# A graph network's edge loop: the first layer split into two-part float32 products, and gather indices copied for four chunks at once

## The chip, the cores and the metric

The kernel runs on one core of a Trainium2 chip. The metric is the device time of one execution in microseconds, the median of three runs. A separate, profiled execution gives the trace.

## What is computed

Two graph layers on 12,500 nodes with 64 features and 200,000 edges, each followed by a residual sum and a layer norm. The first layer, cut to what the edge loop computes:

```
def mlp2(x, w1, b1, w2, b2):
    return relu(x @ w1 + b1) @ w2 + b2

wk = mlp2(edge_features, k_w1, k_b1, k_w2, k_b2)      # 64 -> 64 -> 128, per edge
wv = mlp2(edge_features, v_w1, v_b1, v_w2, v_b2)
k = tensor_product(x[edge_dst], edge_sh, wk, Cqk)      # sum over 64 features and 9 harmonics
v = tensor_product(x[edge_dst], edge_sh, wv, Cv)
attn = einsum('ehd,ehd->eh', q[edge_src], k)           # 8 heads of 16
alpha = softmax of attn over the edges of one edge_src
upd = segment_sum(v * alpha, edge_src)
```

Then `out = x @ W_self + upd @ W_out`, a normalisation over the nodes, the layer norm, a second layer (the mean of the edge features per node, three dense layers) and another layer norm. Edges come sorted by the node over which the softmax and the sums run.

## The kernel before

Three parts run one after the other: a preparation (tables of `q`, weights split into two parts, ranks of the edges), the loop over the edges, and two last stages over the nodes (merging sums, then the dense layers). Each part is a block in which every engine has its own list of instructions; semaphores set the order between engines, and within an engine the list is worked through in order.

The loop takes the edges in 392 chunks of 512 edges, four tiles of 128. It is written as a software pipeline: step `t` has the tensor products of chunk `t`, the inputs of chunk `c = t + 1`, and the sums of chunk `b = t - 6`. Eight steps are unrolled into one turn of a hardware loop.

For a product in nearly full float32, the kernel splits both operands into a high part (the value rounded to the type float32r) and a low part (the rest), and adds three products: high by high, high by low, low by high. The tensor products (L814 to L817) and the second layer of the edge networks (L826 to L829) are made like this. The first layer of the edge networks (L796) is one plain float32 product of 512 columns; the trace shows two records for it.

By engine, one step is:

- SP issues the transfers: the harmonics broadcast over 64 partitions (`harmonics`, two chunks ahead), the edge features for a pair of chunks (`features`, an even chunk and the odd one after it in the two halves of the partitions), the ranks, the masks, and the store of the sums.
- GpSimd gathers the node rows (`gx`, L520) and the `q` rows (`gq`, L525) of chunk `t + 3`, four indirect transfers each, into one of four slots. Ahead of them it waits until the slot is free (`x_full`, `wkq_done`), copies the chunk's eight index columns from `idx_all` to `idxs` (L516), and waits for that copy (`idx_made`). Every fourth step it fetches one more row (L539).
- TensorE: `turned_x(c)` turns the gathered rows into PSUM (L786), `hidden(c)` is the first layer (L796), then `tensor_products(t)` (56 products), for an odd `c` the turning of the pair's features (`turned_features`, L802), the first half of `sums(b)` (L844), the second layer `edge_weights(c)`, and the second half of `sums(b)`. Once in four steps two small transposes follow, in different steps (scores L868, maxima L872).
- VectorE: `products(c)` multiplies the turned rows by the harmonics (`z`, L674), `weigh(b)`, `query_weights(t)`, `hidden_rest(c)` (the low part of the hidden layer, L695), `z_rest(c)` (low parts of `z`, L699 and L708), `keys_and_values(t)`, `scores(t)` (L727), and once in four steps two scans for the segment maxima (L737, L739) and the two operations `below` and `mg`.
- ACT: weights and evictions (L554, L561), the high parts of `z` (L569), the hidden layer's ReLU (L575) and its high part (`hidhi`, L590), for an odd `c` the turned features (L584), the copies of the sums (L598), the segment matrix (L614, L619), and in some steps the counting of rows (L644, L650).

The waits around the first layer on TensorE are those of the feature transfer (`e_in`), of the ReLU that frees the PSUM bank (`hid_done`) and of the copy of the turned features (`et_done`):

```
mm(hbank, w1[:, c.r % 2, :], e2[:, s, :], start=True, stop=True).then_inc(h_full, 1)
```

Of the kernel before, what the change touches and what calls it, by code (L numbers as in the profile page):

```python
# [5 lines left out]
fp32 = mybir.dt.float32  # L6
# [7 lines left out]
P = 128  # L14
# [86 lines left out]
def gnn_kernel(nc, xg, xT, idx, dnow, dbefore, dlast, shT, eT, Wq, Ctp, W1, b1, Wk2, Wv2, b2, Wout, Wself, gamma_beta,  # L101
# [9 lines left out]
    with ctx:  # L111
# [7 lines left out]
        chi = sb("chi", [P, ST, KV], f32r)  # L119
        clo = sb("clo", [P, ST, KV], f32r)  # L120
        w1 = sb("w1", [P, 2, P])
        b1c = sb("b1c", [P, 1])
        w2hi = sb("w2hi", [P, KV], f32r)
        w2lo = sb("w2lo", [P, KV], f32r)
        b2hl = sb("b2hl", [P, KV], f32r)
        ones = sb("ones", [P, P], f32r)
# [12 lines left out]
        idx_all = sb("idx_all", [P, 2 * EC], i32)  # L139
        ndcol = sb("ndcol", [P, EC])  # L140
# [11 lines left out]

        load = sem("load")
# [3 lines left out]
        with ExitStack() as prep:  # L157
# [3 lines left out]
            ctp = ps("ctp", [P, ST, KV])  # L161
            w2 = ps("w2", [P, KV])
# [35 lines left out]
            with nc.Block() as block:  # L198
# [94 lines left out]
                def _(dve):  # L293
# [42 lines left out]
                    dve.wait_ge(w_split, 6)  # L336
# [34 lines left out]
        with ExitStack() as main:  # L371
            ms = lambda name, shape, dt=fp32: main.enter_context(nc.sbuf_tensor(name, shape, dt))
            idxs = ms("idxs", [P, 4, 2 * TC], i32)
# [6 lines left out]
            nmb = ms("nmb", [P, 2, P], bf16)  # L380
            hid = ms("hid", [P, CH])
# [39 lines left out]
            et_full, et_done = sem("et_full"), sem("et_done")  # L421
            at_full, mf_done, mr_done, mt_full, mg_done, below_done = (
# [12 lines left out]
            with nc.Block() as block:  # L435
                @block.sync
                def _(sp):
                    def harmonics(c):
                        s = c.slot(2)
                        if c.old(2):  # L440
                            sp.wait_ge(z_done, 2 * c.value() - 2)
                            sp.sem_inc(sp_passed, 1)
                        at = bass.ds(c.value() * CH, CH)
                        by_d = lambda a: a.unsqueeze(0).broadcast_to([D, a.shape[0], CH])
                        sp.dma_start(shb[0:D, s, :, :], by_d(shT[0:S:2, at])).then_inc(sh_in[s], 16)
                        sp.dma_start(shb[D:P, s, 0:ST - 1, :], by_d(shT[1:S:2, at])).then_inc(sh_in[s], 16)

                    def features(c):
                        s = c.r // 2 % 2
                        if c.old(4):  # L450
                            sp.wait_ge(h_full, c.value() - 2)
                            sp.sem_inc(sp_passed, 1)
                            sp.wait_ge(et_full, c.turn(2) - 1)
                            sp.sem_inc(sp_passed, 1)
                        for k in range(2):
                            sp.dma_start(e2[k * D:(k + 1) * D, s, :], eT[:, bass.ds((c + k).value() * CH, CH)]).then_inc(e_in[s], 16)

                    def targets(c):
                        s = c.slot(2)
                        if c.old(2):  # L460
                            sp.wait_ge(seg_done, c.value() - 1)
                            sp.sem_inc(sp_passed, 1)
                        sp.dma_start(drow[:, s, :], rankd[bass.ds(c.value() * CH, CH)].partition_broadcast(P)).then_inc(d_in[s], 16)

                    def masks(g):
                        s = g.r // GC % 2
                        if g.old(2 * GC):
                            sp.wait_ge(mr_done, g.turn(GC) - 1)
                            sp.sem_inc(sp_passed, 1)
                        for ahead, tile in ((0, nmf), (1, nmb)):  # L470
                            src = newd[bass.ds(g.value() * CH + ahead, GT * P)].rearrange("(t e) -> t e", t=GT)
                            sp.dma_start(tile[:, s, :], src.unsqueeze(1).broadcast_to([GT, H, P])).then_inc(nm_in[s], 16)

                    def store(c):
                        s = c.slot(2)
                        sp.wait_ge(ota_done, c.value() + 1)
                        sp.sem_inc(sp_passed, 1)
                        sp.wait_ge(otm_done, c.value() + 1)
                        sp.sem_inc(sp_passed, 1)
                        sp.wait_ge(otb_done, c.value() + 1)  # L480
                        sp.sem_inc(sp_passed, 1)
                        dst = rows[bass.ds(c.value() * CH, CH), :].rearrange("(t p) w -> p t w", p=P)
# [24 lines left out]
                @block.gpsimd  # L507
                def _(pool):
                    def gathers(c):
# [6 lines left out]
                        nc.gpsimd.tensor_copy(idxs[:, s, :], idx_all[:, bass.ds(c.value() * 2 * TC, 2 * TC)]).then_inc(idx_made, 1)  # L516
                        pool.wait_ge(idx_made, c.value() + 1)
                        pool.sem_inc(pool_passed, 1)
                        for k in range(TC):
                            nc.gpsimd.indirect_dma_start(  # L520
                                out=gx[:, s, k, :], out_offset=None, in_=xg[:, :],
                                in_offset=bass.IndirectOffsetOnAxis(ap=idxs[:, s, k:k + 1], axis=0),
                            ).then_inc(x_in[s], 16)
                        for k in range(TC):
                            nc.gpsimd.indirect_dma_start(  # L525
                                out=gq[:, s, k, :], out_offset=None, in_=qtab[:, :],
                                in_offset=bass.IndirectOffsetOnAxis(ap=idxs[:, s, TC + k:TC + k + 1], axis=0),
                            ).then_inc(q_in[s], 16)

                    gathers(Chunk(0, 0))  # L530
# [15 lines left out]
                def _(act):  # L546
# [24 lines left out]
                    def hidden(c):  # L571
# [3 lines left out]
                        f(hid[:, :], hbank, ACT.Relu, bias=b1c[:, 0:1]).then_inc(hid_done, 1)  # L575

# [44 lines left out]
                    def step(t, find, fetch, count):  # L621
# [34 lines left out]
                    act.wait_ge(lastd_in, 16)  # L656
                    steps(act, step)

                @block.vector
                def _(dve):  # L660
# [30 lines left out]
                    def hidden_rest(c):  # L691
# [3 lines left out]
                        v.tensor_tensor(hidlo[:, :], hid[:, :], hidhi[:, :].bitcast(fp32), ALU.subtract).then_inc(hidlo_done, 1)  # L695

# [54 lines left out]
                    def step(t, find, fetch, count):  # L751
# [21 lines left out]
                    dve.wait_ge(shb_zero, 1)  # L773
                    steps(dve, step)

                @block.tensor
                def _(pe):
# [11 lines left out]
                    def hidden(c):  # L789
                        s = c.r // 2 % 2  # L790
                        pe.wait_ge(e_in[s], 32 * (c.turn(4) + 1))
# [4 lines left out]
                        mm(hbank, w1[:, c.r % 2, :], e2[:, s, :], start=True, stop=True).then_inc(h_full, 1)  # L796
# [77 lines left out]
                    steps(pe, step)  # L874

# [178 lines left out]
        with ExitStack() as fin:  # L1054
# [20 lines left out]
            SS = {k: sem(f"{k}_made") for k in ("r", "y", "dd", "sq", "lg", "rs", "x1", "s0", "h0", "h1", "y2", "dd2", "sq2",  # L1075
                                                "lg2", "rs2", "o")}
            prod_made = sem("products_made")
            PRODUCTS = ("mean", "var", "z0", "z1", "z2", "mean2", "var2")

            def wait_made(engine, name, i, j):  # L1080

                if name in PRODUCTS:
                    engine.wait_ge(prod_made, (i * len(PRODUCTS) + PRODUCTS.index(name)) * GN + (j + 1))
                else:
                    engine.wait_ge(SS[name], i * GN + (j + 1))

# [160 lines left out]
            with ExitStack() as fin2:  # L1248
# [11 lines left out]
                with nc.Block() as block:  # L1260
                    @block.sync
                    def _(sp):
                        def turn(i):
                            for j in range(GN):
                                sp.wait_ge(SS["o"], i * GN + (j + 1))
# [7 lines left out]
                    def _(pe):  # L1273
# [6 lines left out]
                        def product(name, lhsT, after, src, i):  # L1280
                            for j in range(GN):
                                wait_made(pe, after, i, j)
                                t.matmul(bank_of(j), lhsT[:, :], W(src, j), start=True, stop=True).then_inc(prod_made, 1)  # L1283
# [13 lines left out]
                    def _(act):  # L1297
# [15 lines left out]
                        def each_block(name, after, fn, i):  # L1313
                            for j in range(GN):
                                wait_made(act, after, i, j)
                                fn(j).then_inc(SS[name], 1)
# [3 lines left out]
                        def turn(i):  # L1320
                            for j in range(GN):
                                if past(i):
                                    act.wait_ge(SS["o"], i * GN)
                                f(W("r", j), xp[:, ncols(i, j)], ACT.Identity, bias=st[:, 9:10]).then_inc(SS["r"], 1)  # L1324
                            for j in range(GN):
                                if past(i):
                                    act.wait_ge(y_s[j], i * 16)
                                act.wait_ge(SS["dd"], i * GN + (j + 1))
                                f(W("sq", j), W("dd", j), ACT.Square).then_inc(SS["sq"], 1)
# [11 lines left out]
                    def _(dve):  # L1341
# [17 lines left out]
                        def each_block(name, after, fn, i):  # L1359
                            for j in range(GN):  # L1360
                                wait_made(dve, after, i, j)
                                fn(j).then_inc(SS[name], 1)
# [82 lines left out]
```

## Time and profile before

| | us |
|---|---|
| median of three runs | 5317.2 (5316.74 to 5322.68) |
| the profiled execution | 5320.04 |
| its span | 5318.1 |

| engine | busy, share of the span |
|---|---|
| PE (TensorE matmul) | 4829.7 (91%) |
| PEld (TensorE weight load) | 4517.3 (85%) |
| DVE (VectorE) | 4062.1 (76%) |
| ACT (ScalarE) | 3416.6 (64%) |
| POOL (GpSimd) | 3756.6 (71%) |

The mean granted clock of TensorE is 0.963 of full speed. Busy time leaves out register, branch and semaphore instructions. Matmuls are pipelined: a row's duration reaches into the next product's, so the pace of products is read from the distance of their starts. The chain of waits that the profile page follows back from the last instruction covers the last stage alone, and the share of the loop is found from the groups of instructions by line.

### The profile page before, as it was taken

Reading aid. Unit: us, or ns where it says so; the run is one execution under the profiler, and the core shown is the slowest. Engines: PE = TensorE matmul, PEld = TensorE weight load, DVE = VectorE, ACT = ScalarE, POOL = GpSimd, SP = SyncE. Lnnn points to the kernel's source line nnn. Section 1 sums busy time; section 2 is a strip of 40 time slices with the busy share of each in tenths; the row PEclk is TensorE's granted clock in tenths of the full one; section 3 lists DMA queues with packets and bytes.
Section 4 is the critical chain, followed back from the end, with each engine's and each line's share of the span. In section 5 each row is a group of like instructions: output and inputs, shape, how many; then the busy total and the mean of one; then the engine's idle time right before and its main releaser. Section 6 shows DMA issues by size and latency. Waiting matters only on the chain. (4 is left out here: it accounts for less than half of the span.)

```text
span 5318.1 us, 116347 instructions
## 1 busy us (share of the span) xinstructions
PE 4829.7 (91%) x35582; PEld 4517.3 (85%) x35582; DVE 4062.1 (76%) x5044; ACT 3416.6 (64%) x6495; POOL 3756.6 (71%) x3788
## 2 busy tenths in 40 slices
PE   7999999999999999999999999999999999998256
PEld 6888899898899898899999889998988988988243
DVE  5878788787788887787888888787877878887335
ACT  2666666666666666666666666666666666666237
POOL 3777777777777777777777777777777777775370
PEclk9999999999999999999999999999999999999578
DMA  8898889889889998898988989898889989897320
GB/s 214 190 201 200 201 198 202 199 202 200 197 198 199 203 203 197 198 201 199 203 202 200 202 199 204 196 202 202 199 197 200 202 199 203 200 204 163 95 72 25
DMA packets 693459, 1006.46 MB, mean 189 GB/s; under 512 B 120054, under 2 KB 378168, under 8 KB 693160
## 3 DMA queue, kind: packets, MB, share of 16 engines
q1 hardware_dynamic: 574856, 753.93, 62.0%
q0 software_dynamic: 112960, 242.16, 21.3%
q10 hardware_dynamic: 5600, 9.83, 0.6%
q8 instruction: 22, 0.36, 0.0%
q14 instruction: 21, 0.17, 0.0%
HBM read 826.64 MB, written 178.93 MB: 189 GB/s over the span
## 5 line engine op out<-in xcount | busy, mean ns | idle before, releaser
L814 PE MATMUL psum<-chi,zhi 128*128 128x256 f32 x7840 | 2339.0, 305 | 1.7 <-DVE rv L720 1.5
L525 POOL DMA_INDIRECT gq<-qtab,idxs x1568 | 1838.2, 1172 | 478.0 <-issue 478.0
L817 PE MATMUL psum<-clo,zhi 128*128 128x256 f32 x7840 | 2148.7, 283 | 0.0
L520 POOL DMA_INDIRECT gx<-in_xg,idxs x1568 | 1549.5, 988 | 697.1 <-issue 374.1
L816 PE MATMUL psum<-chi,zlo 128*128 128x256 f32 x6272 | 1778.2, 284 | 0.0
L814 PEld LDWEIGHTS psum<-chi,zhi 128*128 128x128 f32 x7840 | 1498.0, 191 | 103.5 <-issue 103.5
L817 PEld LDWEIGHTS psum<-clo,zhi 128*128 128x128 f32 x7840 | 1496.2, 191 | 0.0
L674 DVE TENSOR_TENSOR z<-psum,shb 128x1536 f32<-128x1536 f32 (+1 forms) x784 | 1131.1, 1484 | 391.6 <-PE psum L786 381.5
L569 ACT ACTIVATE zhi<-z 128x1536 fp32r<-128x1536 f32 (+1 forms) x784 | 994.4, 1268 | 471.1 <-DVE z L674 464.4
L816 PEld LDWEIGHTS psum<-chi,zlo 128*128 128x128 f32 x6272 | 1200.0, 191 | 102.8 <-issue 102.8
L699 DVE TENSOR_TENSOR zlo<-z,zhi 128x1536 fp32r<-128x1536 f32 (+1 forms) x784 | 922.4, 1218 | 0.0
L598 ACT ACTIVATE ot<-psum 128x400 f32<-128x400 f32 x784 | 388.9, 496 | 563.4 <-PE psum L844 558.7
L844 PE MATMUL psum<-rv,seg 128*128 128x200 f32 x3136 | 670.1, 336 | 20.8 <-DVE rv L682 16.7
L695 DVE TENSOR_TENSOR hidlo<-hid,hidhi 128x512 fp32r<-128x512 f32 x392 | 271.5, 693 | 531.3 <-ACT hidhi L590 514.0
L844 PEld LDWEIGHTS psum<-rv,seg 128*128 128x128 f32 x3136 | 513.1, 192 | 27.3 <-DVE rv L682 19.6
L614 ACT ACTIVATE far<-drow,ndcol 128x128 f32<-128x128 bf16 x1568 | 501.3, 391 | 13.2 <-issue 0.5
L826 PE MATMUL psum<-b2hl,ones 128*128 128x256 f32 x1568 | 497.3, 317 | 7.0 <-DVE hidlo L695 7.0
L786 PE MATMUL psum<-idn,gx 128*128 128x128 f32 x1568 | 250.4, 284 | 256.3 <-DMA gx<-in_xg,idxs 256.0
L827 PE MATMUL psum<-w2hi,hidhi 128*128 128x256 f32 x1568 | 443.0, 283 | 0.0
L829 PE MATMUL psum<-w2lo,hidhi 128*128 128x256 f32 x1568 | 442.9, 282 | 0.0
L828 PE MATMUL psum<-w2hi,hidlo 128*128 128x256 f32 x1568 | 442.5, 282 | 0.0
L786 PEld LDWEIGHTS psum<-idn,gx 128*128 128x128 f32 x1568 | 185.2, 144 | 301.9 <-issue 265.6
(210 smaller groups left out, 6555.5 us busy)
## 6 DMA issues: line engine op xcount, KB each, us to landing
shb<-in_shT SPq DMA_DIRECT2D x392, 640.0 KB
shb<-in_shT SPq DMA_DIRECT2D x392, 512.0 KB
rows<-ot SPq DMA_DIRECT2D x392, 416.0 KB
e<-in_eT SPq DMA_DIRECT2D x392, 128.0 KB
drow<-rankd SPq DMA_DIRECT2D x392, 128.0 KB
gx<-in_xg,idxs POOLq DMA_INDIRECT x1568
gq<-qtab,idxs POOLq DMA_INDIRECT x1568
qtab<-qs ACTq DMA_DIRECT2D x25, 256.0 KB, 5.7
```

The lines of the kernel that those rows point to most:

```text
L520: nc.gpsimd.indirect_dma_start(out=gx[:, s, k, :], out_offset=None, in_=xg[:, :], in_offset=bass.IndirectOffsetOnAxis(ap=idxs[:, s, k:k + ...
L525: nc.gpsimd.indirect_dma_start(out=gq[:, s, k, :], out_offset=None, in_=qtab[:, :], in_offset=bass.IndirectOffsetOnAxis(ap=idxs[:, s, TC + ...
L569: f(zhi[:, s, j, :], z[:, j, :], ACT.Copy).then_inc(zhi_done, 1)
L614: f(far[:, k * P:(k + 1) * P], drow[:, s, k * P:(k + 1) * P], ACT.Abs, bias=ndcol[:, bass.ds(b.value() * TC + k, 1)]).then_inc(far_done, 1)
L674: v.tensor_tensor(z[:, j, :], xbank.unsqueeze(1).broadcast_to([P, n, CH]), shb[:, s, j, :], ALU.mult).then_inc(z_done, 1)
L699: rest = lambda j: v.tensor_tensor(zlo[:, s, j, :], z[:, j, :], zhi[:, s, j, :].bitcast(fp32), ALU.subtract).then_inc(zlo_done, 1)
L814: mm(tpb[:, k, :], zhi[:, s, j, e], chi[:, j, :], start=(j == 0), stop=False)
L816: mm(tpb[:, k, :], zlo[:, s, j, e], chi[:, j, :], start=False, stop=False)
L817: last = mm(tpb[:, k, :], zhi[:, s, j, e], clo[:, j, :], start=False, stop=(j == ST - 1))
L826: mm(wb[:, k, :], ones[:, :], b2hl[:, :], start=True, stop=False)
L827: mm(wb[:, k, :], hidhi[:, e], w2hi[:, :], start=False, stop=False)
L844: last = mm(gbank[:, 256 * k:256 * k + O + D + H], seg[:, s, t * P:(t + 1) * P], rv[:, b.slot(UN), t, :], start=True, stop=True)
```

## The change

There are four edits.

1. The first layer. `w1` is split in the preparation into `w1hi` and `w1lo`. In the loop ACT copies the features of a pair of chunks to `e2hi` (type float32r), VectorE subtracts to get `e2lo`, once for each pair, and TensorE makes three products per chunk in place of one float32 product. Both tiles have one buffer, so their writers wait until the pair before has had its products (`h_full`). ACT does it at the end of the steps with an odd `c`, after `sums(b, 1)`; VectorE at the end of the same steps, after `scores(t)` and ahead of the segment maxima. `hidden` waits for `e2lo_done` in place of `e_in`; SP's `features` waits for `e2lo_done` in place of `h_full`.
2. The indices. GpSimd copies the index columns of four chunks at once, in the step of the fourth chunk of the group before, ahead of that chunk's gathers; the first chunk of a group waits for it.
3. The tiles that only the loop uses are freed behind it.
4. The semaphores of the last stage, one for each name of a step, become one for each engine.

```
 def features(c):
-    sp.wait_ge(h_full, c.value() - 2)
+    sp.wait_ge(e2lo_done, c.turn(2) - 1)

+def indices(g):
+    nc.gpsimd.tensor_copy(idxs[:, g.r // GC % 2, :],
+                          idx_all[:, bass.ds(g.value() * 2 * TC, GC * 2 * TC)]).then_inc(idx_made, 1)
 def gathers(c):
-    nc.gpsimd.tensor_copy(idxs[:, s, :], idx_all[:, bass.ds(c.value() * 2 * TC, 2 * TC)]).then_inc(idx_made, 1)
-    pool.wait_ge(idx_made, c.value() + 1)
+    if c.r % GC == GC - 1 and (c + 1).there():
+        indices(c + 1)
+    if c.r % GC == 0:
+        pool.wait_ge(idx_made, c.turn(GC) + 1)

+def features_first_part(c):                       # ACT
+    act.wait_ge(e_in[c.r // 2 % 2], 32 * (c.turn(4) + 1))
+    if c.old(2):
+        act.wait_ge(h_full, c.value())
+    f(e2hi[:, :], e2[:, c.r // 2 % 2, :], ACT.Copy).then_inc(e2hi_done, 1)
 def step(t, find, fetch, count):                  # ACT
     ...
         sums(b, 1)
+    if (c + 1).there() and c.r % 2 == 1:
+        features_first_part(c + 1)

+def features_rest(c):                             # VectorE
+    dve.wait_ge(e2hi_done, c.turn(2) + 1)
+    if c.old(2):
+        dve.wait_ge(h_full, c.value())
+    v.tensor_tensor(e2lo[:, :], e2[:, c.r // 2 % 2, :], e2hi[:, :].bitcast(fp32), ALU.subtract).then_inc(e2lo_done, 1)
 def step(t, find, fetch, count):                  # VectorE
     ...
         scores(t)
+    if (c + 1).there() and c.r % 2 == 1:
+        features_rest(c + 1)
     if (g := ended(t, 1)) is not None:
         segment_maxima(g)

 def hidden(c):                                    # TensorE
-    pe.wait_ge(e_in[s], 32 * (c.turn(4) + 1))
+    pe.wait_ge(e2lo_done, c.turn(2) + 1)
     ...
-    mm(hbank, w1[:, c.r % 2, :], e2[:, s, :], start=True, stop=True).then_inc(h_full, 1)
+    mm(hbank, w1hi[:, k, :], e2hi[:, :], start=True, stop=False)
+    mm(hbank, w1hi[:, k, :], e2lo[:, :], start=False, stop=False)
+    mm(hbank, w1lo[:, k, :], e2hi[:, :], start=False, stop=True).then_inc(h_full, 1)
```

## Rows read from the trace of the kernel before

**Rows 1.** GpSimd's groups by line: busy, mean of one; idle before, and its releasers.

```profile
L525 POOL DMA_INDIRECT gq<-qtab,idxs x1568 | 1838.2, 1172 | 478.0 <-issue 478.0
L520 POOL DMA_INDIRECT gx<-in_xg,idxs x1568 | 1549.5, 988 | 697.1 <-issue 374.1 <-POOL idxs L516 318.1 <-PE psum L786 4.0
L516 POOL COPY idxs<-idx_all 128x8 int32 x376 | 118.5, 315 | 1.6
...
L539 POOL DMA_INDIRECT grow<-in_dnow,rslot x101 | 110.5, 1094 | 71.3 <-ACT rslot L654 42.0 <-issue 29.3
```

**Rows 2.** One line, the index copy: durations, and its first and last start.

```profile
L516 POOL COPY idxs<-idx_all x392: 188/201/1673, 63.5 to 4872.8; 128x8 int32 x188, 128x8 int32<-128x8 int32 x8
```

**Rows 3.** Timeline of GpSimd: start, duration, instruction, idle before it.

```profile
3001.59 1.33 POOL L525 DMA_INDIRECT gq<-qtab,idxs  x1 [0.30 <-issue]
3003.22 1.36 POOL L525 DMA_INDIRECT gq<-qtab,idxs  x1 [0.30 <-issue]
...
3005.95 0.96 POOL L520 DMA_INDIRECT gx<-in_xg,idxs  x1 [0.82 <-POOL idxs L516]
```

**Rows 4.** Waits of TensorE: in total, times, longest.

```profile
PE psum L786 <- DMA gx<-in_xg,idxs: 256.0, 120, 15.7
```

**Rows 5.** Timeline of TensorE: four starts of the first layer, one a chunk.

```profile
2599.09 0.59 PE L796 MATMUL psum<-e,w 128*128 128x512 f32 x1
...
2610.81 0.59 PE L796 MATMUL psum<-e,w 128*128 128x512 f32 x1
...
2622.11 0.59 PE L796 MATMUL psum<-e,w 128*128 128x512 f32 x1
...
2636.97 0.65 PE L796 MATMUL psum<-e,w 128*128 128x512 f32 x1
```

**Rows 6.** Timeline of TensorE where a new pair begins.

```profile
3006.72 0.60 PE L786 MATMUL psum<-idn,gx 128*128 128x128 f32 x4
3007.16 1.02 PE L796 MATMUL psum<-e,w 128*128 128x512 f32 x2
...
3008.14 0.28 PE L816 MATMUL psum<-chi,zlo 128*128 128x256 f32 x1
3008.25 0.28 PE L817 MATMUL psum<-clo,zhi 128*128 128x256 f32 x1
```

**Rows 7.** Timeline of ACT in the same stretch.

```profile
3006.98 0.48 ACT L598 ACTIVATE ot<-psum 128x400 f32<-128x400 f32 x1
3007.36 0.22 ACT L554 ACTIVATE rv<-below 128x32 f32<-128x32 f32 x1
```

**Rows 8.** Timeline of VectorE around it.

```profile
3002.01 2.35 DVE L699 TENSOR_TENSOR zlo<-z,zhi 128x1536 fp32r<-128x1536 f32 x2
...
3006.32 0.68 DVE L727 TENSOR_REDUCE attn<-kq 128x32 f32<-128x512 f32 x1
3007.08 0.42 DVE L737 TENSOR_TENSOR_SCAN mf<-nmf,psum 128x128 f32<-128x128 bf16 x1
...
3007.89 1.76 DVE L674 TENSOR_TENSOR z<-psum,shb 128x1536 f32<-128x1536 f32 x1
...
3019.15 1.75 DVE L674 TENSOR_TENSOR z<-psum,shb 128x1536 f32<-128x1536 f32 x1
```

**Rows 9.** Groups by line and shape, the two nearest to the new operations.

```profile
L695 DVE TENSOR_TENSOR hidlo<-hid,hidhi 128x512 fp32r<-128x512 f32 x392 | 271.5, 693 | 531.3 <-ACT hidhi L590 514.0 <-issue 17.3
...
L590 ACT ACTIVATE hidhi<-hid 128x512 fp32r<-128x512 f32 x392 | 243.0, 620 | 0.0
```

**Rows 10.** Timeline of VectorE at the end of the preparation.

```profile
61.21 1.99 DVE L368 COPY ndcol<-psum 128x448 f32<-128x448 f32 x4 [21.14 <-PE psum L252]
```

**Rows 11.** Busy time, granted clock (PEclk), DMA share of three stretches.

```profile
2584.40:2587.40 3.00, 0.65 (x4) 0.34 (x4) 0.65 (x2) 2.46 (x7) 1.97 (x3) 1.00 1.08 232
2588.00:2598.60 10.60, 10.60 (x83) 10.12 (x82) 8.80 (x10) 5.56 (x11) 7.95 (x9) 1.00 0.79 179
2636.50:2641.00 4.50, 4.50 (x20) 3.74 (x21) 3.57 (x4) 1.78 (x2) 3.47 (x4) 0.62 0.70 193
```

More of the change, by code:

```diff
@@ L116, in sem @@
             return ctx.enter_context(nc.semaphore(name))
[L119 to L126, printed above, removed]
         wout = sb("wout", [O, 2, P])
@@ L138, in gnn_kernel @@
         epsc = sb("epsc", [P, 1])
-        idx_all = sb("idx_all", [P, 2 * EC], i32)
-        ndcol = sb("ndcol", [P, EC])
         nodeh = sb("nodeh", [P, NT + 1])
@@ L151, in gnn_kernel, with eb @@
         banks = [psum[:, i * 512:(i + 1) * 512] for i in range(8)]
+        edges = ctx.enter_context(ExitStack())
+        def eb(name, shape, dt=fp32):
+            return edges.enter_context(nc.sbuf_tensor(name, shape, dt))
+        chi = eb("chi", [P, ST, KV], f32r)
+        clo = eb("clo", [P, ST, KV], f32r)
+        w1hi = eb("w1hi", [P, 2, P], f32r)
+        w1lo = eb("w1lo", [P, 2, P], f32r)
+        b1c = eb("b1c", [P, 1])
+        w2hi = eb("w2hi", [P, KV], f32r)
+        w2lo = eb("w2lo", [P, KV], f32r)
+        b2hl = eb("b2hl", [P, KV], f32r)
+        ones = eb("ones", [P, P], f32r)
+        idx_all = eb("idx_all", [P, 2 * EC], i32)
+        ndcol = eb("ndcol", [P, EC])
         load = sem("load")
@@ L161, in gnn_kernel @@
             ctp = ps("ctp", [P, ST, KV])
+            w1 = ps("w1", [P, 2, P])
             w2 = ps("w2", [P, KV])
@@ L335, in _ @@
                     v.tensor_copy(b2hl[:, :], b2p[:, :]).then_inc(w_split, 1)
-                    dve.wait_ge(w_split, 6)
+                    v.tensor_copy(w1hi[:, :, :], w1[:, :, :]).then_inc(w_split, 1)
+                    dve.wait_ge(w_split, 7)
+                    v.tensor_tensor(w1lo[:, :, :], w1[:, :, :], w1hi[:, :, :].bitcast(fp32), ALU.subtract)
                     v.tensor_tensor(by_head(clo[:, :, 0:O]), to_head(ctp[:, :, 0:O]), by_head(chi[:, :, 0:O].bitcast(fp32)), ALU.subtract)
@@ L372, in gnn_kernel @@
             ms = lambda name, shape, dt=fp32: main.enter_context(nc.sbuf_tensor(name, shape, dt))
-            idxs = ms("idxs", [P, 4, 2 * TC], i32)
+            idxs = ms("idxs", [P, 2, GC * 2 * TC], i32)
             gx = ms("gx", [P, 4, TC, 2 * D])
@@ L380, in gnn_kernel @@
             nmb = ms("nmb", [P, 2, P], bf16)
+            e2hi = ms("e2hi", [P, CH], f32r)
+            e2lo = ms("e2lo", [P, CH], f32r)
             hid = ms("hid", [P, CH])
@@ L421, in gnn_kernel @@
             et_full, et_done = sem("et_full"), sem("et_done")
+            e2hi_done, e2lo_done = sem("e2hi_done"), sem("e2lo_done")
             at_full, mf_done, mr_done, mt_full, mg_done, below_done = (
@@ L515, in gathers @@
                             pool.sem_inc(pool_passed, 1)
-                        nc.gpsimd.tensor_copy(idxs[:, s, :], idx_all[:, bass.ds(c.value() * 2 * TC, 2 * TC)]).then_inc(idx_made, 1)
-                        pool.wait_ge(idx_made, c.value() + 1)
-                        pool.sem_inc(pool_passed, 1)
+                        if c.r % GC == GC - 1 and (c + 1).there():
+                            indices(c + 1)
+                        if c.r % GC == 0:
+                            pool.wait_ge(idx_made, c.turn(GC) + 1)
+                            pool.sem_inc(pool_passed, 1)
+                        at = c.r % GC * 2 * TC
+                        ids = idxs[:, c.r // GC % 2, at:at + 2 * TC]
                         for k in range(TC):
@@ L521, in gathers @@
                                 out=gx[:, s, k, :], out_offset=None, in_=xg[:, :],
-                                in_offset=bass.IndirectOffsetOnAxis(ap=idxs[:, s, k:k + 1], axis=0),
+                                in_offset=bass.IndirectOffsetOnAxis(ap=ids[:, k:k + 1], axis=0),
                             ).then_inc(x_in[s], 16)
@@ L526, in gathers @@
                                 out=gq[:, s, k, :], out_offset=None, in_=qtab[:, :],
-                                in_offset=bass.IndirectOffsetOnAxis(ap=idxs[:, s, TC + k:TC + k + 1], axis=0),
+                                in_offset=bass.IndirectOffsetOnAxis(ap=ids[:, TC + k:TC + k + 1], axis=0),
                             ).then_inc(q_in[s], 16)
+                    indices(Chunk(0, 0))
                     gathers(Chunk(0, 0))
@@ L656, in _ @@
                     act.wait_ge(lastd_in, 16)
+                    features_first_part(Chunk(0, 0))
                     steps(act, step)
@@ L773, in _ @@
                     dve.wait_ge(shb_zero, 1)
+                    features_rest(Chunk(0, 0))
                     steps(dve, step)
@@ L789, in hidden @@
                     def hidden(c):
-                        s = c.r // 2 % 2
-                        pe.wait_ge(e_in[s], 32 * (c.turn(4) + 1))
+                        pe.wait_ge(e2lo_done, c.turn(2) + 1)
                         if c.old(1):
@@ L795, in hidden @@
                             pe.wait_ge(et_done, c.turn(2))
-                        mm(hbank, w1[:, c.r % 2, :], e2[:, s, :], start=True, stop=True).then_inc(h_full, 1)
+                        k = c.r % 2
+                        mm(hbank, w1hi[:, k, :], e2hi[:, :], start=True, stop=False)
+                        mm(hbank, w1hi[:, k, :], e2lo[:, :], start=False, stop=False)
+                        mm(hbank, w1lo[:, k, :], e2hi[:, :], start=False, stop=True).then_inc(h_full, 1)
                     def turned_features(c):
@@ L874, in _ @@
                     steps(pe, step)
+        edges.close()
         with ExitStack() as mend:
@@ L1074, in gnn_kernel @@
             st_d, st_a, st_pe = sem("stats_dve"), sem("stats_act"), sem("stats_pe")
[L1075 to L1078, printed above, removed]
+            MADE = {"pe": ("mean", "var", "z0", "z1", "z2", "mean2", "var2"),
+                    "act": ("r", "sq", "lg", "rs", "h0", "h1", "sq2", "lg2", "rs2"),
+                    "dve": ("y", "dd", "x1", "s0", "y2", "dd2", "o")}
+            made_by = {e: sem(f"blocks_made_by_{e}") for e in MADE}
             def wait_made(engine, name, i, j):
[L1082 to L1085, printed above, removed]
+                for e, names in MADE.items():
+                    if name in names:
+                        engine.wait_ge(made_by[e], (i * len(names) + names.index(name)) * GN + (j + 1))
             with ExitStack() as fin1:
@@ L1264, in turn @@
                             for j in range(GN):
-                                sp.wait_ge(SS["o"], i * GN + (j + 1))
+                                wait_made(sp, "o", i, j)
                                 sp.dma_start(out[:, ncols(i, j)], W("sq", j)).then_inc(y_s[j], 16)
@@ L1282, in product @@
                                 wait_made(pe, after, i, j)
-                                t.matmul(bank_of(j), lhsT[:, :], W(src, j), start=True, stop=True).then_inc(prod_made, 1)
+                                t.matmul(bank_of(j), lhsT[:, :], W(src, j), start=True, stop=True).then_inc(made_by["pe"], 1)
                         def turn(i):
@@ L1315, in each_block @@
                                 wait_made(act, after, i, j)
-                                fn(j).then_inc(SS[name], 1)
+                                fn(j).then_inc(made_by["act"], 1)
                         act.wait_ge(st_d, 6)
@@ L1322, in turn @@
                                 if past(i):
-                                    act.wait_ge(SS["o"], i * GN)
-                                f(W("r", j), xp[:, ncols(i, j)], ACT.Identity, bias=st[:, 9:10]).then_inc(SS["r"], 1)
+                                    wait_made(act, "o", i + (-1), GN - 1)
+                                f(W("r", j), xp[:, ncols(i, j)], ACT.Identity, bias=st[:, 9:10]).then_inc(made_by["act"], 1)
                             for j in range(GN):
@@ L1327, in turn @@
                                     act.wait_ge(y_s[j], i * 16)
-                                act.wait_ge(SS["dd"], i * GN + (j + 1))
-                                f(W("sq", j), W("dd", j), ACT.Square).then_inc(SS["sq"], 1)
+                                wait_made(act, "dd", i, j)
+                                f(W("sq", j), W("dd", j), ACT.Square).then_inc(made_by["act"], 1)
                             each_block("lg", "var", lambda j: f(W("lg", j), bank_of(j), ACT.Ln, bias=epsc[:, 0:1]), i)
@@ L1361, in each_block @@
                                 wait_made(dve, after, i, j)
-                                fn(j).then_inc(SS[name], 1)
+                                fn(j).then_inc(made_by["dve"], 1)
                         def turn(i):
```

## The prediction

> **What bounds the kernel now.** Nearly the whole span is one loop over 392 chunks: its first index copy starts at 63.5 us, its last at 4872.8 [rows 2]. So I read the loop. First, GpSimd's groups by line [rows 1]. Its gathers and their copies are busy 1838.2 + 1549.5 + 118.5 + 110.5 = 3616.7 us, and the idle ahead of them is 478.0 + 697.1 + 71.3 = 1246.4 us, together 4863 us: the whole loop. What ended that idle is "issue" or GpSimd's own copy (318.1 us); for TensorE the gathers waited 4.0 us in all. The reader is to see there an engine whose pauses are its own. So GpSimd runs its list without a pause, one chunk in (4872.8 − 63.5)/391 = 12.30 us, and this is the loop's pace.
>
> The waits of TensorE agree: L786, the turning of the gathered rows, waits 256.0 us for their transfer [rows 4]. Where? The starts of the first layer show it [rows 5]: 2599.09, 2610.81, 2622.11, 2636.97, that is 11.72, 11.30 and 14.86 us. The first chunk of a pair (call it E) takes 11.30, the second (O) 11.72 if nothing is late; but ahead of a new E the gather is often late, here by over 3 us. TensorE's own pair, without waits, is 11.72 + 11.30 − 0.11 = 22.91 us (of each two pairs, one carries the turning of scores and one that of maxima, 0.11 each by the four turnings of L786, which take 3007.16 − 3006.72 = 0.44 [rows 6]; these two intervals hold one each), against 24.60 of GpSimd. So there are two bounds close together: GpSimd at 12.30 a chunk and TensorE at 11.46. VectorE is near too: from one `z` to the next, 3007.89 to 3019.15, is 11.26 us [rows 8], in which it waits only for ACT's `hidhi`, 514.0 us over all chunks [rows 9].
>
> **The change, part by part.**
>
> *Indices.* Per chunk GpSimd loses its copy (118.5/376 = 0.315 us) and the wait behind it (318.1/392 = 0.81) [rows 1]; the first gather then gets the usual gap of 0.30 that stands ahead of the other seven [rows 3]. Added is a copy of 32 columns for four chunks, ahead of a gather that doesn't wait for it. No row shows 32 columns: between one copy of 8 (0.315) and four (1.26), so 0.08 to 0.32 a chunk; I take 0.09, because the nearest row is a single small copy. Saved: 0.315 + 0.81 − 0.30 − 0.09 = 0.73 us (0.50 at worst). GpSimd's pace becomes 11.57 us (11.80): 286 us less, if nothing else bound the loop. Earlier gathers also mean that the 256 us of waits vanish: at 0.5 us gained per chunk GpSimd gets ahead until the four slots are full, and then waits for TensorE.
>
> *First layer on TensorE.* The two records of the float32 product start at 3007.16; the second product of the tensor product starts at 3008.14, and products of 256 columns follow each other by 0.115 [rows 6]: 0.98 − 0.12 = 0.86 us. Three products of 512 columns in the two-part type, by the pace of the 256-column ones of that type: 3 x 2 x 0.115 = 0.69. Saved: 0.17 a chunk, 0.34 a pair. (From above: if each took as long as one of today's two records, 3 x 0.43 = 1.29, a loss of 0.86 a pair; from below: three at 256 columns, 0.35, a gain of 1.02. I take the first, because the 256-column product of the same type is the nearest row.)
>
> *The split of the features.* Once per pair ACT writes `e2hi` and VectorE `e2lo`. In ACT's order it stands behind the second `sums` of the O step, in VectorE's behind `scores`; and on TensorE `hidden` of E is the second thing of the next step, with all tensor products queued behind it. In the O step that ends at 3006.7: ACT copies the second half of the sums from 3006.98 for 0.48 us, and its next instruction begins at 3007.36 [rows 7]. There `e2hi` would start; by L590, the same form, it takes 0.62 [rows 9]: 3007.98. VectorE is free since 3007.00 (end of `scores` [rows 8]), and takes 0.69 by L695 [rows 9]: with 0.04 for the hand-over, my estimate, 3008.71. With 0.05 more TensorE starts at 3008.76 instead of 3007.16: a stall of **1.60 us a pair**. The chain starts from TensorE's own last sums, so nothing of the new pair's time covers it; only a wait for a late gather would have. VectorE itself waits 1.0 us for `e2hi`, with the two scans and `z` of E queued behind; that `z` moves from 3007.89 to at most 3009.5; its later work follows TensorE's later step and has 0.2 to 1.0 us to spare: two steps of 11.26, `e2lo` 0.69 and the scans 0.81 (3007.08 to 3007.89) are 24.0 us in every second pair, 23.2 in the others. ACT has idle time in each step for 0.62. The features themselves landed a pair earlier, so SP's new wait costs nothing.
>
> *The rest.* The split of W1 adds two VectorE operations in the preparation, under 1 us, ahead of 21.14 us in which VectorE waits for TensorE [rows 10]: nothing; without that cover it would be that 1 us, once. The last stage counts by engine in place of by name, with each wait at the same event; the tiles freed after the loop issue nothing: 0 for both.
>
> *The sum.* TensorE's pair: 22.91 + 1.60 − 0.34 = 24.17 us, 12.085 a chunk. GpSimd, 2 x 11.57 = 23.14, now lies under it, VectorE just under. So the loop goes from 12.30 to 12.085: 0.215 x 391 = 84 us less. The profiled execution took 5320.0 us (its span is 5318.1): 5236. The median of the runs shown is 2.8 lower, 5317.2: **5233 us**. Of GpSimd's 286 us only 84 are left, because the stall lifts TensorE's pair from 22.57 to 24.17, 314 us over the 196 pairs.
>
> *A rule weighed.* The longest gathers of `gq` lie beside VectorE's `zlo`: 1.33 and 1.36 us beside `zlo`'s 3002.01 to 3004.36, where the gather behind them takes 0.96 [rows 3, 8]. The Trainium skill, "SBUF — State Buffer", section "Who interferes with whom" and the box on DVE and GpSimd ahead of it, says that VectorE and GpSimd share one pair of SBUF ports, and that a VectorE operation with two SBUF inputs keeps GpSimd from reading SBUF until it ends. `e2lo` is such an operation; by the rule GpSimd would lose up to its 0.69 us a pair. The trace agrees for `zlo`. By it GpSimd's pair would be 23.83 instead of 23.14, still under TensorE's 24.17, so the sum stays, but only just.
>
> **The rivals.**
>
> *Slower: the hand-over over three engines is dearer than rows of two engines show.* Place: TensorE ahead of `hidden` of E. Gain and loss cancel when the stall is 24.60 − 22.91 + 0.34 = 2.03 us, 0.43 more than I put. Each hand-over stands behind a further wait (`e_in`, `h_full`), and GpSimd's own hand-over from a copy to its reader takes 0.81 [rows 3]. At 0.40 more for each of ACT to VectorE and VectorE to TensorE, the stall is 2.40: 24.97 a pair, 0.37 x 196 = 73 us more: 5390 us. For it: in every second pair VectorE has 0.2 us to spare. Against it: L695 waits 514.0 us in all for L590 [rows 9], which is 1.3 a chunk and so part of its step of 11.26, and no row there shows a lost 0.4 besides. (The dear products of above would be another way: 24.17 + 0.34 + 0.86 = 25.37 a pair, 0.77 x 196 = 151 us more, 5468 us.)
>
> *Same: the transfers bound, not GpSimd.* While TensorE waited for the gather at 2584.40 the DMA engines were busy throughout (1.08), and 0.79 afterwards [rows 11]. If earlier gathers only queue behind the broadcast of the harmonics, the late gathers stay and hide the split: 12.30 a chunk, 5317 us. Against it: the 0.79 leaves room.
>
> *Much faster: the stall is hidden*, and GpSimd's 11.57 is the pace: 5317 − 286 = 5031 us. Engines take their lists in order, so I see no way for `e2hi` to come before the sums.
>
> *The clock.* After the wait that ended at 2587.4 the granted clock was 1.00 (2.4 GHz), after the longer one ahead of 2636.97 it was 0.62 over 4.5 us, part of it at 1.2 GHz [rows 11]. The new idle stretch, 1.1 us between the turning and `hidden`, is shorter than either. If it did fall each pair, the 0.38 x 4.5 = 1.7 us lost each time makes 333 us: 5566.
>
> **How the numbers follow.** Forecast 0.68, with a range of its own from 5194 (stall 1.40 us) to 5284 (1.86); hidden stall 0.06; transfers 0.09; dear hand-over or dear products 0.15; clock 0.02. Under 0.2%, 10 us, no difference can be told. Faster: 0.68 + 0.06 and a little of the transfers' case, 0.75; same 0.08; slower 0.17. For 8 in 10 the range takes the forecast's and the same-case: 5150 to 5335.
>
> **What would show it.** Right: GpSimd's gathers get waits on TensorE (`x_full`); L786's wait for the transfer is near zero; a new wait of about 1.1 us ahead of the first layer, ended by VectorE's `e2lo`, in every second chunk, and a pair of 24.2 us. Wrong: waits for `gx` still in the hundreds of us, a stall of the first layer over 2 us, or three products that take over 0.9 us together.

## The result, and the profile after

The changed kernel takes 5453.6 us (median of 4 runs, 5449.1 to 5466.0), the kernel before 5319.9: a ratio of 1.0255, interval 1.0236 to 1.0274. It was forecast at 5233 us, so it is slower where it was forecast faster.

Most steps of the forecast are in the trace. Waits of TensorE, VectorE and GpSimd in the changed kernel: total, times, longest.

```profile
PE psum L840 <- DVE e2lo L736: 285.3, 195, 2.1
PE psum L872 <- DVE hidlo L730: 102.4, 47, 4.9
...
PE psum L830 <- DMA gx<-in_xg,idxs: 15.7, 1, 15.7
```

```profile
DVE hidlo L730 <- ACT hidhi L622: 572.4, 391, 2.6
DVE e2lo L736 <- ACT e2hi L607: 192.6, 193, 11.2
DVE rv L717 <- ACT rv L579: 138.5, 53, 5.7
```

```profile
POOL idxs L525 <- DVE ww L724: 213.6, 92, 5.2
POOL gx L544 <- DVE ww L724: 88.5, 44, 2.3
```

The late gathers are gone: L786's 256.0 us [rows 4] are L830's 15.7, one wait at the start. GpSimd is ahead and waits, 302 us in all, for a slot that VectorE's `ww` frees (the forecast named TensorE as the one to wait for). The first layer waits for `e2lo` in every second chunk, 285.3/195 = 1.46 us.

Five starts of the first layer, timeline of TensorE, to be read beside [rows 5]:

```profile
2627.13 0.50 PE L840 MATMUL psum<-e2hi,w1hi 128*128 128x512 f32 x1 [1.38 <-DVE e2lo L736]
...
2638.37 0.48 PE L840 MATMUL psum<-e2hi,w1hi 128*128 128x512 f32 x1
...
2651.70 0.49 PE L840 MATMUL psum<-e2hi,w1hi 128*128 128x512 f32 x1 [1.56 <-DVE e2lo L736]
...
2665.27 0.48 PE L840 MATMUL psum<-e2hi,w1hi 128*128 128x512 f32 x1
...
2679.27 0.50 PE L840 MATMUL psum<-e2hi,w1hi 128*128 128x512 f32 x1 [1.43 <-DVE e2lo L736]
```

The first pair, 2627.13 to 2651.70, is 24.57 us, near the forecast's 24.17. The second is 27.57. That is one pair in four: every eighth chunk, one turn of the unrolled loop. What is late there begins on ACT. Timeline of ACT (start, duration, instruction, idle before it):

```profile
2650.22 0.62 ACT L607 ACTIVATE e2hi<-e 128x512 fp32r<-128x512 f32 x1
2650.74 0.66 ACT L678 ACTIVATE signs<-grow,nodeh 128x448 bf16<-128x448 int32 x1
2651.30 0.19 ACT L678 ACTIVATION_READ_ACCUMULATOR signs<-grow,nodeh  x1
2656.85 0.23 ACT L579 ACTIVATE rv<-below 128x32 f32<-128x32 f32 x1 [5.36 <-issue]
```

ACT is idle for 5.36 us, and "issue" says that no event of another engine ended it. The pause then runs on. Timelines of VectorE and of TensorE in the same turn (on TensorE L872 begins the second layer of the edge networks, L860 the tensor products):

```profile
2657.11 0.69 DVE L717 TENSOR_TENSOR rv<-rv 128x512 f32<-128x512 f32 x1 [2.54 <-ACT rv L579]
2658.19 0.69 DVE L724 TENSOR_TENSOR ww<-ww,gq 128x512 f32<-128x512 f32 x1 [0.39 <-ACT ww L586]
2661.49 0.69 DVE L730 TENSOR_TENSOR hidlo<-hid,hidhi 128x512 fp32r<-128x512 f32 x1 [2.60 <-ACT hidhi L622]
```

```profile
2662.23 0.39 PE L872 MATMUL psum<-b2hl,ones 128*128 128x256 f32 x1 [2.17 <-DVE hidlo L730]
...
2666.63 0.36 PE L860 MATMUL psum<-chi,zhi 128*128 128x256 f32 x1 [0.42 <-DVE rv L761]
```

Over the whole run, ACT's waits, and the instruction queue of the profile page:

```profile
ACT rv L579 <- issue: 243.8, 46, 6.5
```

```profile
q14 instruction: 251, 2.06, 0.1%
```

and the same queue on the page of the kernel before:

```profile
q14 instruction: 21, 0.17, 0.0%
```

### The profile page after: what moved, and what is told of

Its sections match the earlier page's. It is cut to its first block and busy times, and to the rows that moved or that the text cites. A ratio compares the mean times of both kernels' runs of the same rounds, so it can differ in the third digit from the quotient of the medians.

```text
span 5447.3 us, 117140 instructions
## 1 busy us (share of the span) xinstructions
PE 4814.7 (88%) x35974; PEld 4622.4 (85%) x35974; DVE 4186.5 (77%) x5242; ACT 3516.2 (65%) x6691; POOL 3764.9 (69%) x3494
## 3 DMA queue, kind: packets, MB, share of 16 engines
q14 instruction: 251, 2.06, 0.1%
## 5 line engine op out<-in xcount | busy, mean ns | idle before, releaser
L544 POOL DMA_INDIRECT gx<-in_xg,idxs x1568 | 1960.5, 1250 | 593.2 <-issue 503.3
L860 PE MATMUL psum<-chi,zhi 128*128 128x256 f32 x7840 | 2161.4, 282 | 8.6 <-DVE rv L761 8.6
L549 POOL DMA_INDIRECT gq<-qtab,idxs x1568 | 1551.3, 989 | 477.8 <-issue 476.0
L860 PEld LDWEIGHTS psum<-chi,zhi 128*128 128x128 f32 x7840 | 1477.2, 188 | 33.5 <-issue 16.9
L863 PEld LDWEIGHTS psum<-clo,zhi 128*128 128x128 f32 x7840 | 1477.1, 188 | 0.0
L862 PEld LDWEIGHTS psum<-chi,zlo 128*128 128x128 f32 x6272 | 1181.4, 188 | 16.1
L890 PE MATMUL psum<-rv,seg 128*128 128x200 f32 x3136 | 681.0, 341 | 20.6 <-DVE rv L717 16.4
L872 PE MATMUL psum<-b2hl,ones 128*128 128x256 f32 x1568 | 504.1, 321 | 102.4 <-DVE hidlo L730 102.4
L840 PE MATMUL psum<-e2hi,w1hi 128*128 128x512 f32 x392 | 192.9, 492 | 285.3 <-DVE e2lo L736 285.3
L586 ACT ACTIVATE ww<-psum 128x1024 f32<-128x1024 f32 x392 | 396.5, 1011 | 15.8 <-PE psum L875 15.8
## 6 DMA issues: line engine op xcount, KB each, us to landing
qtab<-qs ACTq DMA_DIRECT2D x25, 256.0 KB, 5.1
```

Of the source, the lines that this page charges most:

```text
L544: nc.gpsimd.indirect_dma_start(out=gx[:, s, k, :], out_offset=None, in_=xg[:, :], in_offset=bass.IndirectOffsetOnAxis(ap=ids[:, k:k + 1], ...
L549: nc.gpsimd.indirect_dma_start(out=gq[:, s, k, :], out_offset=None, in_=qtab[:, :], in_offset=bass.IndirectOffsetOnAxis(ap=ids[:, TC + k:T ...
L860: mm(tpb[:, k, :], zhi[:, s, j, e], chi[:, j, :], start=(j == 0), stop=False)
L862: mm(tpb[:, k, :], zlo[:, s, j, e], chi[:, j, :], start=False, stop=False)
L863: last = mm(tpb[:, k, :], zhi[:, s, j, e], clo[:, j, :], start=False, stop=(j == ST - 1))
L872: mm(wb[:, k, :], ones[:, :], b2hl[:, :], start=True, stop=False)
```

## The experiments

**The start of ACT's list moved by 70.**

```
+ for _ in range(70):
+     act.sem_inc(act_passed, 1)     # ACT's list, ahead of the loop
  steps(act, step)
```

> The changed kernel with 70 empty semaphore increments in ACT's list ahead of the loop; nothing inside the loop differs. Moving its start by 70 instructions puts it back into fewer pieces: the pause goes, q14 is back near 21, and the four pairs of a turn all take 24.5 us: 5453 - 46 x 3.55 = 5290 us (5260 to 5320). Rival W (work): the pause belongs to the work at the end of the turn (the split of the features followed by the count of rows): it stays at 5.3 us, 5453 us.

Measured: 5283.7 us, ratio to the kernel before 0.9956 (0.9942 to 0.997). The pause is gone from ACT's waits, and the queue is back:

```profile
q14 instruction: 22, 0.18, 0.0%
```

```profile
PE psum L842 <- DVE e2lo L738: 285.9, 195, 2.1
```

The stall ahead of the first layer is as it was. Only where ACT's list starts differs, and it is worth some 160 to 170 us: 5453.6 − 5283.7 = 169.9 us between the medians, of which up to 11 us can come from the two times apart, because the kernel before took 5308.9 us beside this run and 5319.9 beside the changed kernel. Rival W fell.

**The kernel before, moved by 30.** The same edit with 30 in the kernel before.

> The kernel before with 30 empty semaphore increments in ACT's list ahead of the loop, and no part of the change. Theory F: the loop's list then also reaches into one more 8 KB piece: a pause of about 5 us ahead of ACT's first instruction of each turn (46 times, some 240 us in all) and some 250 packets on q14. In time less than that, since TensorE's work has 0.8 us a chunk to spare against GpSimd: 5320 to 5480 us. Rival W: no pause, q14 near 21 packets, 5318 us.

Measured: 5302.3 us, ratio 0.9995 (0.9985 to 1.0004): no difference, and so under the expected range, which had left room for a cost. But the pause is there, without any of the change:

```profile
ACT rv L554 <- issue: 207.3, 46, 5.4
```

```profile
q14 instruction: 253, 2.06, 0.1%
```

So the kernel before lay close to the edge, and would have hidden the pause: TensorE had 0.8 us a chunk to spare against GpSimd, 6.7 a turn, against a pause of 207.3/46 = 4.5 us. In the changed kernel the bound is TensorE's own list with its waits (last sums, then ACT, VectorE and the first layer), and it has nothing to spare.

**The start moved by 128.**

Measured: 5449.5 us, ratio 1.0256 (1.0236 to 1.0277); the pause is back:

```profile
ACT rv L579 <- issue: 239.9, 46, 6.7
```

```profile
q14 instruction: 252, 2.06, 0.1%
```

It is not the longer way into the loop that heals, and the picture is the same again after 128 instructions. The Trainium skill, "Perfetto Trace Analysis", section "The 4-stage abstract model", gives 64 bytes an instruction, which makes 128 of them the 8.2 KB of a packet. Counting ACT's instructions in the traces (the preparation's loop once), its loop stands at 274 to 574 in the kernel before, 303 to 603 with 30 more, 287 to 597 in the changed one, 357 to 667 with 70, 415 to 725 with 128 and 357 to 663 in `early` below. With pieces of 128 whose first starts 43 to 65 instructions earlier than my count, the runs with a pause are those where the loop touches four pieces, and those without touch three. That is a rule fitted to these six lists and not tried on a seventh; how ACT's store works inside was not seen.

**The indices alone.** The kernel before with only `indices` and the changed `gathers`; ACT's list is untouched.

> The kernel before with the indices copied for four chunks at once and nothing else of the change; ACT's list is that of before. If GpSimd alone sets the pace before (12.30 us a chunk) and the steps of the prediction hold, its pace becomes 11.57, TensorE's 11.46 and VectorE's about 11.36 lie just under: 5031 to 5070 us, waits for gx near zero. Rival T (transfers set the pace): the waits for gx stay, 5317 us.

Measured: 5021.7 us, ratio 0.9484 (0.945 to 0.9519). GpSimd's groups by line, and TensorE's wait for the gathers:

```profile
L535 POOL DMA_INDIRECT gq<-qtab,idxs x1568 | 1838.1, 1172 | 477.9 <-issue 475.8 <-PE psum L797 1.5 <-DVE ww L700 0.3
L530 POOL DMA_INDIRECT gx<-in_xg,idxs x1568 | 1541.3, 983 | 464.5 <-issue 460.5 <-POOL idxs L511 3.0 <-PE psum L797 0.9
...
L511 POOL COPY idxs<-idx_all 128x32 int32 x94 | 59.7, 635 | 0.3
```

```profile
PE psum L797 <- DMA gx<-in_xg,idxs: 19.2, 3, 15.6
```

The kernel before took 5308.9 us beside this run, so it saves 287 us; it lies 9 us under the expected range. The bound has changed. The busy time of TensorE in one stretch, behind the stretch and its length (then weight loads, VectorE, ACT, GpSimd, granted clock, DMA share, GB/s):

```profile
1000.00:4600.00 3600.00, 3599.79 (x27627) 3441.42 (x27626) 3084.21 (x3747) 2586.57 (x4930) 2806.23 (x2638) 1.00 0.95 213
```

TensorE is busy in 3599.8 of 3600 us, and a turn is 92.25 us long (starts of the first layer, eight chunks apart), which is its own pace: 23.06 a pair. GpSimd gets ahead of it at first: its first gather of a chunk starts 12.0 us before the chunk is turned at chunk 28 and 23.7 us before at chunk 112. From there the distance stays, though GpSimd waits for next to nothing (0.9 + 1.5 + 0.3 us in the rows); why it falls into TensorE's pace is not shown. The transfers were never the bound. This version beats both kernels.

**The first layer alone**, with 70 increments ahead of ACT's loop and the indices copied per chunk: the changed kernel with the old gathers, so edits 3 and 4 are in it too.

> The kernel before with the first layer split as in the change and the indices copied per chunk as before, and 70 empty increments ahead of ACT's loop, so that no pause comes from there. If the split's stall and GpSimd's pace are the two bounds and the larger one counts: GpSimd's 12.30 us a chunk against TensorE's 12.24 (measured with the 70 increments): 5300 to 5350 us, with late gathers left in part. If the split costs TensorE its time beside GpSimd's pace: 1.6 - 0.1 us a pair on top of 24.6, 5600 us.

Measured: 5303.0 us, ratio 0.9984 (0.9974 to 0.9994). Waits of TensorE:

```profile
PE psum L831 <- DVE e2lo L727: 202.5, 172, 1.6
PE psum L821 <- DMA gx<-in_xg,idxs: 108.1, 81, 15.9
```

The stall of the split and the late gathers share the same place, the start of a pair, and cover each other: the larger counts. Alone, the first layer's change is worth next to nothing (under 0.3%); beside the indices it costs 5283.7 − 5021.7 = 262 us with the split at this place, since it keeps TensorE from the pace that they allow.

**Both halves of the split earlier.**

```
  edge_weights(t)                    # ACT
+ features_first_part(c + 1)         # odd c; from behind sums(b, 1)
  ...
  query_weights(t)                   # VectorE
+ features_rest(c + 1)               # odd c; from behind scores(t)
```

> The changed kernel with the 70 increments ahead of the loop, and with the split of the features moved: on ACT from behind the second sums to behind edge_weights of the same step, on VectorE from behind scores to behind query_weights, where both wait for other things before. If the stall of 1.6 us a pair ahead of the first layer is the place of the split, it goes: GpSimd's 11.57 is the pace again, 5030 to 5080 us. If the stall is the work itself (0.62 us of ACT and 0.69 us of VectorE per pair, wherever they stand), the time stays where the run with the 70 increments alone is, 5290 us.

Measured: 5075.4 us, ratio 0.9568 (0.9552 to 0.9584). No wait for `e2lo` is left in TensorE's list, so the stall was the place, not the work. It is still 54 us behind the indices alone:

```profile
PE psum L832 <- DMA gx<-in_xg,idxs: 89.2, 26, 15.4
```

```profile
L549 POOL DMA_INDIRECT gq<-qtab,idxs x1568 | 1797.1, 1146 | 477.8 <-issue 476.9 <-ACT rslot L688 0.6 <-DVE ww L726 0.3
L544 POOL DMA_INDIRECT gx<-in_xg,idxs x1568 | 1633.4, 1042 | 464.6 <-issue 447.9 <-POOL idxs L525 16.7
```

GpSimd's gathers are busy 1797.1 + 1633.4 = 3430.5 us against 3379.4 with the indices alone, 51 us more, and TensorE waits for gathers again. So GpSimd is the bound there and slower by about the difference. The trace shows where its gathers take longer, though no run tried it. In `early`, `e2lo` stands directly behind VectorE's `rv` and `ww`. Between 300 and 4600 us the gathers that overlap one of these three, and none of the operations around `zlo` (`hidlo`, `zlo`, the low part written over `zhi`), together take 83 us more than 0.94 each; with the indices alone, where there is no `e2lo`, it is 58. Beside the operations around `zlo` it is 362 against 346. More than half of the difference thus lies at the new place of `e2lo`. TensorE itself has become quicker: where no gather is late, a turn takes 91.1 us, against 92.25 with the indices alone.

**ACT's half alone earlier.**

> The changed kernel with the 70 increments, and only ACT's half of the split moved to behind edge_weights; VectorE's half stays behind scores. Of the 1.6 us of stall, VectorE's wait for ACT (0.9 to 1.0 us in the rows with 70 increments) goes and its own 0.69 us stays on the path: a pair of 24.48 - 1.0 = 23.5 us for TensorE, 11.74 a chunk, about the pace of GpSimd in the run with both halves moved: 5075 to 5100 us. If only VectorE's place mattered, 5284 us.

Measured: 5136.7 us, ratio 0.9667 (0.965 to 0.9683), 37 us over the range: a miss in size. VectorE's list around a new pair, and TensorE's wait:

```profile
2610.35 0.67 DVE L770 TENSOR_REDUCE attn<-kq 128x32 f32<-128x512 f32 x1
2610.95 0.68 DVE L738 TENSOR_TENSOR e2lo<-e,e2hi 128x512 fp32r<-128x512 f32 x1
2612.34 2.89 DVE L711 TENSOR_TENSOR z<-psum,shb 128x1536 f32<-128x1536 f32 x2
```

```profile
PE psum L842 <- DVE e2lo L738: 138.9, 194, 2.1
```

VectorE no longer waits for ACT; `e2lo` follows `scores` at once. The wait of TensorE halves (285.9 to 138.9), 138.9/194 = 0.72 us a pair remain: VectorE's own 0.68 is on the path, as expected. But `scores`, behind which `e2lo` starts, now ends 0.59 us after the start of the turning (median of the trace) where it ended 0.37 after it, which the sum left out: a pair takes 23.72 us in place of 23.5.

## Why the prediction was wrong

*GpSimd as the bound, 0.73 us a chunk from the indices:* right for the kernel before. The 286 us meet the measured 287 partly by luck. The idle ahead of the gathers of `gx` fell from 697.1 [rows 1] to 464.5 us, 0.59 a chunk where 0.81 − 0.30 = 0.51 was put, and the copy of 32 columns took 0.635, 0.16 a chunk where 0.09 was put, so two misses cancel. And with the indices alone it is TensorE's pace that counts, 11.53 a chunk where the prediction read 11.46 from two intervals, and not GpSimd's 11.57.

*The transfers as the bound:* wrong, as forecast; the waits for `gx` went with GpSimd's pace alone.

*The stall of 1.60 us a pair at the place of the split:* right. The chain came out nearly as worked out. Timelines of ACT, VectorE and TensorE at a new pair of the changed kernel:

```profile
2601.34 0.62 ACT L607 ACTIVATE e2hi<-e 128x512 fp32r<-128x512 f32 x1
2602.00 0.69 DVE L736 TENSOR_TENSOR e2lo<-e,e2hi 128x512 fp32r<-128x512 f32 x1 [0.90 <-ACT e2hi L607]
```

```profile
2600.67 0.60 PE L830 MATMUL psum<-idn,gx 128*128 128x128 f32 x4
2602.74 0.50 PE L840 MATMUL psum<-e2hi,w1hi 128*128 128x512 f32 x1 [1.48 <-DVE e2lo L736]
2603.08 0.40 PE L841 MATMUL psum<-e2lo,w1hi 128*128 128x512 f32 x1
2603.31 0.39 PE L842 MATMUL psum<-e2hi,w1lo 128*128 128x512 f32 x1
2603.54 0.28 PE L860 MATMUL psum<-chi,zhi 128*128 128x256 f32 x1
2603.66 0.28 PE L862 MATMUL psum<-chi,zlo 128*128 128x256 f32 x1
```

The first and second hand-over take 0.04 and 0.05 us, as put. An odd chunk, without a stall, looks like this on TensorE:

```profile
2638.01 0.60 PE L830 MATMUL psum<-idn,gx 128*128 128x128 f32 x4
2638.37 0.48 PE L840 MATMUL psum<-e2hi,w1hi 128*128 128x512 f32 x1
...
2639.26 0.28 PE L862 MATMUL psum<-chi,zlo 128*128 128x256 f32 x1
```

From the start of the turning (L830) to the first layer (L840) it is 2.07 us in the first and 0.36 in the second: a stall of 1.71. The wait that the profile counts, from the end of the turning's record, is 1.46 in the mean, where the prediction's sign was about 1.1.

*The products, 0.17 us saved a chunk:* nearly right. From the first product of the layer to the second of the tensor product it is 0.89 us without a stall (0.92 behind one) and was 0.98 [rows 6]; and the first layer follows the turning's start by 0.36 where it took 0.44. That is 0.17 in all. By the turns it is a little less: 92.25 with the indices alone, 91.1 in `early`, 0.28 a pair where 0.34 was put.

With the 70 increments, and so without the pause, a pair takes 24.48 us where 24.17 was forecast, and the whole 5283.7 us, at the upper end of the forecast's own range (5284). Of the 0.31, TensorE's own pair is 0.15 (23.06 for 22.91), the stall 0.10 and the products 0.06.

*The rest, nothing:* right. From the end of ACT's loop to the end of the span it is 460.6 us with the indices alone, where edits 3 and 4 are not in, and 460.3 with the 70 increments, where they are.

*ACT, "idle time in each step for 0.62":* the step that failed. The instruction itself fits; what it does to ACT's list was put at nothing, without a reason. The ten more instructions of the loop and the ones ahead of it pushed the list over an edge, at 243.8/46 = 5.3 us a turn. Of that about 3.6 us reach the end in each of 46 turns (a turn takes 101.5 us in the mean, 97.9 with the 70 increments), 160 to 170 us in all, by way of VectorE and TensorE as the rows above show. No rival had this. The "dear hand-over" had the right sign, but the hand-overs cost what was put; the 5468 us of the dear products lie near the measured 5453.6 by luck, since the products were not dear; and the clock did not fall (0.969 of full speed in the mean, 0.963 before).

The row that could have warned stands on the page of before: the instruction queue moved 21 packets in all, fewer than the loop has turns, so the loop ran without fetching, and a longer list can only lose that. The Trainium skill, "Runtime: NRT & Kernel Launch", section "Instruction fetch mechanics", says that an engine's instruction store is filled in order in blocks, and that a taken branch whose target has left it must wait for a fetch. The trace agrees, with 46 pauses at 46 jumps; where that section puts blocks of 16 KiB, the packets here are 8.2 KB, and the run moved by 128 instructions repeats the picture at half such a block.

*The weighed rule on the ports:* it cost nothing here. With 70 increments, the 193 gathers that overlap `e2lo` by over 0.3 us take 0.95 us in the mean, as those beside `scores` do (0.94); the 397 beside `zlo` take 2.19. It is not always so: in the run of the first layer alone, 109 gathers beside `e2lo` take 1.16. What decides it, the length of the run of such operations or the moment at which a gather meets it, was not tried.

## What to carry to other kernels

Before adding instructions to an unrolled hardware loop, count the loop's list on each engine and read the instruction queues' packets on the page: if they stand still, ask whether the longer list still fits; a pause with the releaser "issue" at the first instruction of each turn, and a queue of instructions that moves, are the signs, and moving the list's start is the test. Read two bounds that are near each other separately: here the indices alone gave 5.2%, and the other edit of the same change took it back. A split whose result heads the next step's list belongs where its engines wait anyway, not behind the last thing that the step needs.

## What was not expected of the hardware

- From the branch that jumps back to the next instruction, ACT's loop takes 4.3 to 5.1 us in the mean of a run where it must fetch, and 0.23 to 0.24 where not, for lists of 301 to 311 instructions. In the first case ACT goes on 1.1 to 1.6 us after a packet of the instruction queue has landed, in every turn of the three runs.
- Whether it must depends on where the list starts: 70 instructions ahead heal it, 128 bring it back, and 30 bring it to the kernel before.
- A kernel can carry that pause at no cost: the kernel before with 46 of them was within 0.15% of itself.
